# First layer of a four-layer cross-attention kernel: head stacks on 64 partitions, scores as products over 64-row tiles of the array

**Profile.** How to read it: one execution, slowest core, us unless ns; L and a number is a source line. 1 busy time by engine, 2 the same in 40 slices (tenths; PEclk the granted TensorE clock), 3 DMA queues, 4 the chain that set the end, 5 groups by cost and what they waited for, 6 DMA issues and landing times.

```text
span 622.0 us, 12034 instructions; the slowest of 8 cores (613.8 to 622.0 us)
## 1 busy us (share of the span) xinstructions
PE 571.5 (92%) x4600; PEld 436.5 (70%) x4600; DVE 359.1 (58%) x846; ACT 359.2 (58%) x647; POOL 291.7 (47%) x269
## 2 busy tenths in 40 slices
PE   3699999999999998989998989999999979999994
PEld 2555656576677666778886666899998967777763
DVE  3176676676674354245365478753853247666877
ACT  5545567577866577546635736563433437775670
POOL 4710244265255116895413663543942124784463
PEclk9659999999999999999996999999999979999998
DMA  6893126029223534784666485062422322600001
GB/s 131 183 262 99 42 77 146 18 86 177 67 82 95 141 76 150 238 212 149 172 170 197 122 199 173 22 179 69 152 69 60 111 59 104 150 22 1 1 18 51
DMA packets 36760, 70.50 MB, mean 113 GB/s; under 512 B 6764, under 2 KB 8640, under 8 KB 35424
## 3 DMA queue, kind: packets, MB, share of 16 engines
q1 hardware_dynamic: 34544, 57.94, 35.5%
q10 hardware_dynamic: 2160, 11.80, 5.6%
HBM read 51.22 MB, written 16.25 MB: 108 GB/s over the span
## 4 chain that ended last, share of the span: by engine, by line
PE 68%; ACT 9%; DMA 8%; POOL 7%; issue 3%; DVE 2%; SPq 2%; DVEq 0%; ACTq 0%
PE jobs L292 18%; PE attended L719 14%; PE scores_t L686 9%; PE scores L640 8%; PE scores_t L292 7%; PE scores L292 4%; PE attended L292 4%; ACT probs L897 3%; DMA weights_a_raw<-w_wq 3%; PE scores_t L681 2%; PE scores_t L659 2%; DMA key_stack<-bounce 2%; DMA query_stack<-bounce 1%; DVE minus_max L1115 1%; DMA mask_bytes<-key_mask 1%
## 5 line engine op out<-in xcount | busy, mean ns | idle before, releaser
L897 ACT ACTIVATE probs<-scores_t 128x512 f32<-128x512 f32 x256 | 146.3, 599 | 90.0 <-PE scores_t L686 84.4
L1115 DVE TENSOR_REDUCE minus_max<-scores 128x1 fp32r<-128x512 f32 (+1 forms) x192 | 126.9, 686 | 89.3 <-PE scores L640 88.5
L640 PE MATMUL scores<-key_stack,query_stack 97*128 97x512 f32 (+2 forms) x384 | 113.4, 356 | 7.4 <-DVE minus_max L1115 3.7
L686 PE MATMUL scores_t<-query_stack,key_stack 101*128 101x256 f32 (+1 forms) x512 | 111.7, 304 | 6.6 <-ACT probs L897 3.9
L686 PEld LDWEIGHTS scores_t<-query_stack,key_stack 101*128 101x128 f32 (+1 forms) x512 | 87.9, 194 | 42.3 <-ACT probs L897 14.9
L640 PEld LDWEIGHTS scores<-key_stack,query_stack 97*128 97x128 f32 (+1 forms) x384 | 66.6, 198 | 29.7 <-DVE minus_max L1115 15.9
L719 PE MATMUL attended<-probs,values 128*32 128x256 f32 x1024 | 69.6, 390 | 2.8 <-ACT probs L897 2.5
L1105 DVE CUSTOM_DVE_ANT_0 scores<-scores,mask_clamped 128x256 f32<-128x256 f32 x128 | 51.5, 449 | 28.8 <-PE scores L640 28.3
L1399 POOL TENSOR_TENSOR natural<-natural 128x512 fp32r<-128x512 f32 (+1 forms) x28 | 35.1, 1253 | 59.4 <-ACT natural L960 43.9
L1414 POOL TENSOR_TENSOR probs_halved<-probs 128x512 f32<-128x512 f32 x32 | 41.2, 1296 | 31.3 <-PE attended L719 21.4
L719 PE MATMUL attended<-probs,ones 128*32 128x256 f32 x768 | 52.0, 389 | 0.0
(11 more groups left out here) (186 smaller groups left out, 1016.6 us busy)
## 6 DMA issues: line engine op xcount, KB each, us to landing
bounce<-natural SPq DMA_DIRECT2D x28, 512.0 KB, 3.6
query_stack<-bounce SPq DMA_DIRECT2D x48, 256.0 KB, 5.1
key_stack<-bounce SPq DMA_DIRECT2D x24, 256.0 KB, 5.4
ff_chunk_raw<-w_fc SPq DMA_DIRECT2D x16, 256.0 KB, 3.5
ff_chunk_raw<-w_proj SPq DMA_DIRECT2D x16, 256.0 KB, 3.4
key_stack<-bounce SPq DMA_DIRECT2D x24, 128.0 KB, 4.7
ctx_raw<-ctx SPq DMA_DIRECT2D x4, 512.0 KB, 4.7
weights_b_raw<-w_wk ACTq DMA_DIRECT2D x2, 1024.0 KB, 6.4
```

The lines of the kernel that those rows point to most:

```text
L640: last = pe.matmul(SB[:, n % 2, i * layer.keys:(i + 1) * layer.keys], stack_q(u, depth, qt, q0 + i * P, P), keys, start=True, stop=True)
L686: last = pe.matmul(bank[:, kk * TOK:(kk + 1) * TOK], KS[0:layer.depth, par, blk, (k % 2) * P:(k % 2 + 1) * P], stack_q(u, layer.depth, qt, ...
L897: act.activation(PR[:, steps[u, s] % 2, j, :], AB[:, v % 2, :], ACT.Exp, scale=layer.scale).then_inc(act_done, 1)
L1115: dve.tensor_reduce(dst, src, AX.X, ALU.max, negate=True).then_inc(maxima_done, 1)
```

**Old kernel.**

- time, median of 3 runs (lowest to highest): 625.53 us (625.46 to 629.28)
- profiled execution: its time, its span: 624.0 us, 622.0 us (slowest core)
- spans of the 8 cores: 613.8 to 622.0 us
- PE busy, x4600: 571.5 us (92%)
- weight loads (PEld): 436.5 us (70%)
- VectorE (DVE): 359.1 us (58%)
- ScalarE (ACT): 359.2 us (58%)
- GpSimd (POOL): 291.7 us (47%)
- chain that ended last: PE 68%; ACT 9%; DMA 8%; POOL 7%; issue 3%
- HBM: 108 GB/s over the span

**Reference program.**

```python
# layer 0: x, kv are (2, 256, 512) on a core; h = 16 heads, d = 16
q = einsum('oc,bct->bot', Wq, x) + bq      # reshaped to (b, 16, 512, 16)
k = einsum('oc,bct->bot', Wk, kv) + bk     # reshaped to (b, 16, 16, 512)
v = einsum('oc,bct->bot', Wv, kv) + bv
attn = softmax(where(kv_mask, einsum('bhqd,bhdk->bhqk', q * 0.25, k), -inf))
mean = attn @ v;  ex2 = attn @ (v * v);  std = sqrt(relu(ex2 - mean * mean))
out = (masked_instance_norm(x) * std + mean) * mask
# layers 1 and 2: 16 heads of 32, 256 keys; then a feed-forward block; layer 3: 32 query heads on 8 key heads of 16
```

**Modification.** In the first layer each head's stack has 64 partitions: the stack of an even head lies on partitions 0 to 63, that of an odd head on 64 to 127, and both `scores` and `scores_t` contract over 64 rows. Within each half, rows 0 to 31 and 48 to 63 hold the parts, row 32 the mask, row 33 the maxima. Key stacks take 8 slots instead of 16. The order of the four `scores` of a step becomes head, next head, head, next head. The maxima of a step pair are turned by four products instead of two, and copied by two activations over 2 partitions instead of one over 5. The moves of a query stack become six of 16 rows and two of one row, where they were three of 32 rows; the mask row is moved twice. The one-hot rows, which the second layer still uses, are written after the last units of the first. The plan of times is a new one.

```diff
--- before.py
+++ after.py
@@ -15,6 +15,8 @@
 DM = 512
 BANK = 512
 ROW1 = 96
+TILE = 64
+ROW0 = 32
 NEG = -1.0e30
 INNER = 2048
 HT = INNER // P
@@ -41,9 +43,10 @@
         self.scale = scale
         self.ahead = row_steps + 1
         self.halved = name == 3
-
-
-L0 = Layer(0, DM, 8, 2, 2, 2, 4, 1, 0.25)
+        self.paired = name == 0
+
+
+L0 = Layer(0, DM, 8, 2, 2, 1, 1, 2, 0.25)
 L1 = Layer(1, TOK, 4, 1, 1, 4, 4, 1, 32 ** -0.5)
 L2 = Layer(2, TOK, 4, 1, 1, 4, 4, 1, 32 ** -0.5)
 L3 = Layer(3, TOK, 8, 1, 2, 1, 2, 2, 1.0)
@@ -69,17 +72,22 @@
 def key_slot(layer, head):
 
     if layer.name == 0:
-        return head
+        return head // 2
     if layer.name == 3:
         return 8 * (head // 4) + 2 * (head % 2) + (head // 2) % 2
     return 8 * (head // 8) + 2 * (head % 4) + (head // 4) % 2
 
 
+def tile_rows(head):
+
+    return slice(TILE * (head % 2), TILE * (head % 2) + TILE)
+
+
 def scored(layer, s, j):
 
     if layer.name == 0:
-        p, h = s // 2, 2 * (s % 2) + j // 2
-        return 2 * (p // 2) + h // 2, (p % 2) * TOK + (j % 2) * P, 4 * (p // 2) + h
+        p, h = s // 2, 2 * (s % 2) + j % 2
+        return 2 * (p // 2) + s % 2, (p % 2) * TOK + j // 2 * P, 4 * (p // 2) + h
     if layer.name == 3:
         return 2 * s + j // 2, 0, 2 * (s // 2) + j % 2
     return 4 * s + j, 0, 4 * s + j
@@ -101,116 +109,116 @@
 
 
 PLAN = {
-    0: dict(at=7.4838, lead=10.58, rows=1.69, attend=[5.4, 6.83], normal=[4.7879, 7.5842, 9.136]),
...
-    4: dict(at=142.9018, lead=5.9171, rows=1.78, attend=[5.8988, 5.8998], normal=[3.4243, 3.86, 4.2091]),
...
+    0: dict(at=8.916, lead=10.5522, rows=1.69, attend=[5.4, 6.83], normal=[4.7727, 7.5408, 9.136]),
...
+    4: dict(at=144.6203, lead=5.9171, rows=0.5973, attend=[5.8988, 5.8998], normal=[1.8341, 3.0832, 4.2091]),
...
 }
 
 
 EVENTS = [
...
-    (-73.4796, "onehot", 0, 0), (-67.5514, "stacks", 0), (-66.793, "split_ctx", 0), (-52.7664, "consts", 0), (-51.6583, "WS", "w0", 0),
...
+    (-45.0004, "norm_mask", 0), (-42.2055, "unit_rows", 0, 0), (-41.6276, "J", 0, "K"), (-41.2256, "J", 0, "Q"),
...
+    (120.6159, "WS", "q1", 3), (120.9074, "stack", 4, "K0"), (121.2351, "P", 4, "K1"), (121.4387, "WS", "q1", 1), (121.6153, "ln_stats", 5),
+    (121.7874, "WS", "q1", 0), (122.2517, "J", 4, "K1"), (122.7403, "onehot", 0, 0), (123.3259, "onehot", 0, 2), (123.6259, "onehot", 0, 3),
...
...
@@ -421,13 +429,14 @@
     PS = pl.new("probs_halved", [P, 4, TOK], F32, xn_at)
     PS3 = pl.new("probs_halved_3", [P, 4, TOK], F32, c_at)
     NM3 = pl.new("minus_max_3", [P, 2, 2, 2, P], F32R, xn_at)
+    NM0 = pl.new("minus_max_0", [P, 2, 2, 2, TILE + ROW0 + 2], F32R, SBUF_BASE + (16 + 8) * 1024)
     BV = pl.new("value_bias", [P, DM], F32)
     BO = pl.new("out_bias", [P, DM], F32)
     RC = pl.new("reciprocals", [P, TOK], F32)
     RT = pl.new("reciprocals_turned", [P, 16], F32)
     IDF = pl.new("ident", [P, P], F32)
     IDR = pl.new("ident_r", [P, P], F32R)
-    NM = pl.new("minus_max", [P, 2, 1, 2, L0.depth], F32R)
+    NM = pl.new("minus_max", [P, 2, 1, 2, L1.depth], F32R)
     mr_at = pl.at
     MRR = pl.new("mask_row", [P, DM], F32R)
     MRF = pl.new("mask_row_f", [P, TOK], F32, mr_at + 1024)
...
@@ -487,7 +496,7 @@
     def minus_max(u, s):
         layer = UNITS[u][0]
         n = row_sets[u, s // layer.row_steps] % 2
-        return (NM3 if layer.name == 3 else NM)[:, n]
+        return {0: NM0, 3: NM3}.get(layer.name, NM)[:, n]
 
     def ctx_part(u, h):
 
...
@@ -574,7 +584,7 @@
 
     def mask_moves(u):
 
-        return 16 * (u // 2 + 1) + (16 if UNITS[u][0].name == 3 else 0)
+        return 16 * sum(2 if UNITS[v][0].name in (0, 3) else 1 for v in range(u % 2, u + 1, 2))
 
     def split_dst(u, job):
 
@@ -614,13 +624,13 @@
     with nc.Block() as block:
         @block.tensor
         def _(pe):
-            def stack_q(u, depth, qt, q0, n):
+            def stack_q(u, rows, qt, q0, n):
                 par = u % 2
                 if UNITS[u][0].name == 0:
                     qt = 2 * qt + q0 // TOK
                 elif UNITS[u][0].name != 3:
                     qt = key_slot(UNITS[u][0], qt)
-                return QS[0:depth, par, qt, q0 % TOK:q0 % TOK + n]
+                return QS[rows, par, qt, q0 % TOK:q0 % TOK + n]
 
             def do_scores(u, s, j):
 
@@ -633,12 +643,12 @@
                     pe.wait_ge(ff_done, 2)
                 qt, q0, head = scored(layer, s, j)
                 slot = key_slot(layer, head)
-                depth = ROW1 + (layer.name != 3)
-                keys = (KS[0:depth, u % 2, 2 * slot:2 * slot + 2, :].rearrange("p a n -> p (a n)")
-                        if layer.name == 0 else KS[0:depth, u % 2, slot, :])
+                rows = tile_rows(head) if layer.paired else slice(0, ROW1 + (layer.name != 3))
+                keys = (KS[rows, u % 2, 2 * slot:2 * slot + 2, :].rearrange("p a n -> p (a n)")
+                        if layer.name == 0 else KS[rows, u % 2, slot, :])
                 for i in range(BANK // layer.keys):
                     last = pe.matmul(SB[:, n % 2, i * layer.keys:(i + 1) * layer.keys],
-                                     stack_q(u, depth, qt, q0 + i * P, P), keys, start=True, stop=True)
+                                     stack_q(u, rows, qt, q0 + i * P, P), keys, start=True, stop=True)
                 last.then_inc(scores_ready, 1)
 
             def ab_free(op):
...
@@ -675,6 +685,7 @@
                 qt, q0, head, k0 = transposed(layer, s, j)
                 slot = key_slot(layer, head)
                 par = u % 2
+                rows = tile_rows(head) if layer.paired else slice(0, layer.depth)
                 masked = layer.name == 3
                 if masked and not filled:
                     for h in (HI, LO):
@@ -683,8 +694,8 @@
                 for kk in range(2):
                     k = k0 + kk
                     blk = 2 * slot + k // 2 if layer.name == 0 else slot
-                    last = pe.matmul(bank[:, kk * TOK:(kk + 1) * TOK], KS[0:layer.depth, par, blk, (k % 2) * P:(k % 2 + 1) * P],
-                                     stack_q(u, layer.depth, qt, q0, TOK), start=not masked, stop=not masked or kk == 1,
+                    last = pe.matmul(bank[:, kk * TOK:(kk + 1) * TOK], KS[rows, par, blk, (k % 2) * P:(k % 2 + 1) * P],
+                                     stack_q(u, rows, qt, q0, TOK), start=not masked, stop=not masked or kk == 1,
                                      skip_group_check=filled)
                 last.then_inc(act_ready, 1)
 
@@ -853,11 +864,12 @@
                 pe.wait_ge(m_moved[u % 2], mask_moves(u))
                 if u < 2:
                     pe.wait_ge(stack_ones, u + 1)
-                    pe.wait_ge(onehot_done, 4 * u + 4)
+                    pe.wait_ge(unit_rows_done, 2 * u + 2)
                     pe.wait_ge(consts_set, 1)
                     pe.wait_ge(identr_done, 1)
                 if u in (4, 5):
                     pe.wait_ge(stack_ones, u - 1)
+                    pe.wait_ge(onehot_done, 4 * (u - 3))
                 if name == 3:
                     pe.wait_ge(mk_lo, u - 7)
 
@@ -910,10 +922,15 @@
                 act.wait_ge(act_ready, v + 1)
                 qt, q0 = transposed(layer, s, 0)[:2]
                 bank = AB[ROW1:layer.depth, v % 2, :]
-                if layer.name == 0:
+                if layer.paired:
                     slot = 2 * qt + q0 // TOK
-                    dst = QS[ROW1:layer.depth, u % 2, slot:slot + 3:2, :]
-                elif layer.name == 3:
+                    for first in (ROW0, TILE + ROW0):
+                        rows = slice(first, first + 2)
+                        last = act.activation(QS[rows, u % 2, slot:slot + 3:2, :],
+                                              AB[rows, v % 2, :].rearrange("p (t n) -> p t n", t=2), ACT.Copy)
+                    last.then_inc(act_done, 1)
+                    return
+                if layer.name == 3:
                     dst = QS[ROW1:layer.depth, u % 2, qt:qt + 2, :]
                 else:
                     slot = key_slot(layer, qt)
@@ -1041,11 +1058,19 @@
                 if n + 1 == fc_banks[HT - 1]:
                     act.activation(ST8[:, 9:10], ST8[:, 8:9], ACT.Exp, scale=0.0)
 
+            def do_unit_rows(par, t):
+
+                act.wait_ge(ident_done, 3)
+                act.wait_ge(stack_zeroed, par + 1)
+                rows, column = slice(TILE * t + ROW0, TILE * t + ROW0 + 2), 4 * (1 - t)
+                act.activation(KS[rows, par, 0:8, :], OHF[rows, column:column + 1].unsqueeze(2).to_broadcast([2, 8, TOK]),
+                               ACT.Copy).then_inc(unit_rows_done, 1)
+
             def do_onehot(par, r):
 
-                act.wait_ge(ident_done, 2)
-                dst = KS[ROW1:L0.depth, par, :, :].rearrange("p (a r f) n -> p a r (f n)", a=2, r=4)[:, :, r, :]
-                src = OHF[ROW1:L0.depth, r:r + 1].unsqueeze(2).to_broadcast([L0.depth - ROW1, 2, 2 * TOK])
```

(105 more changed lines are left out.)

27 lines of the change are left out of this document (6 added, 21 removed), and 142 rows, old and new, of the table EVENTS.

**Effect.** New time over old: 1.0397, so slower.

| | before | after |
|---|---|---|
| time, median of 4 runs (lowest to highest) | 626.57 us (625.46 to 629.28) | 651.4 us (650.71 to 653.93) |
| ratio, 95% interval | 1 | 1.0397 (1.0351 to 1.0444) |
| profiled execution: spans of the cores | 613.8 to 622.0 us | 640.0 to 648.9 us |
| mean granted clock of the cores | 0.961 to 0.977 | 0.941 to 0.951 |
| PE, ACT, DVE busy | 571.5, 359.2, 359.1 us | 582.1, 377.1, 368.1 us |

The kernel became 4% slower. The page after shows its core, slice by slice; the line PEclk is the granted clock in tenths. Behind it stands the same line of the kernel before, whose slices are 15.6 us long.

A forecast was written before the change was run, and what follows sets the result against it. TensorE was taken to bound the kernel through most of the first layer; 10 us saved at the array and 2 at the start, against 9 or 10 added, made it about 3 us faster: 622 us, range 609 to 634.

The forecast's parts named there:

- The overlap: First layer: second half of a scores_t runs beside the scores, 0.2 us per half step; 13 us at most, ten likelier.
- Changing between tile shapes: First layer's 16 row blocks of maxima: untiled between tiled products, perhaps 0.1 us each; with 0.24 for two more products, 5 us.
- The start: Before the first layer: more moves delay the first query stack about 1.5 us; moved onehot activations and smaller memsets return about 2.
- The second copy of the maxima: First layer: two activations of 590 ns, the second needed before the next scores_t; partly hidden behind attended products, 2 us.
- The strongest way to the other side: First layer: the two row tiles do not overlap in this order, only rows, copies and moves remain: 634 us.

**Why the prediction was wrong.**

The first layer is worked in four units; a unit's time runs from the last `probs` of the one before to its own last. `scores` and `scores_t` are the two products of queries and keys, `probs` the exponential that ScalarE takes of `scores_t`, and `attended` the product of `probs` with the values. The prediction was 622 us, in a range of 609 to 634; the kernel took 651.4 us, 1.0397 times the time before (1.0351 to 1.0444).

**The main cause: the contraction over 64 rows kept TensorE at its lower clock in the first unit.** The prediction took its durations of TensorE from stretches at full clock and had no term for the clock: this is the first step that failed. The change spent 27.1 us of the first unit at the granted clock 0.5 (1.2 GHz) where the kernel before spent 4.8, and the unit took 49.5 us for 38.4 (medians of the cores). With the changed kernel's products contracting over all 128 rows again, and everything else of the change left in, the clock came back (2.5 us at the lower level), the unit took 39.4 us and the ratio fell from 1.0397 to 1.0264. With the kernel before cut to 64 rows and nothing else changed, the first unit ran at the lower level from end to end on all cores, 63.7 us, and the kernel took 662.3 us for 627.1. So a third of the loss, some 8 us of 25, comes back when the rows do, although the overlap of tiles is lost with them; it is the largest single cause that the runs separate. In the unit itself it is everything: 22.3 us more at half the clock are worth 11.2 us at full clock, an estimate, and the unit lost 11.1. The later units did not suffer in the same way: with 64 rows in the kernel before, units 2 and 3 had no time at the lower level. The first unit comes out of a start in which the slowest core of each kernel sits at 0.59 from 20 to 40 us, so what the short products did is keep the clock from rising; once up, it mostly stayed up.

The Trainium skill, "TensorE: Matmul & The Clock Gate", section "What's actually happening", says that the clock is throttled by default and that activity releases it. The trace agrees only in part: with 64 rows TensorE was busy 20.00 of 20 us in three windows running and was granted 0.50, so that matmuls without a gap did not bring the higher level here; with 97 and 101 rows in the same script they did. The measurement decides.

**The overlap: right that it happens, wrong in what it pays.** The prediction let the second half of a `scores_t` run beside the `scores` of the other row tile, 0.2 us in each half step, 10 us in all, and took all of it off the path because TensorE was busy all the time. The trace shows starts 0.01 us apart. From the ninth `probs` of the second unit to the last of the third, on the cores that had full clock throughout, the distances from one `scores` or `scores_t` matmul to a next one of either kind come to 18.1 us a core for 24.6 before (sums of start-to-start distances in the traces): 6.5 us saved. The whole stretch took 71.8 us for 73.0, and the third unit 42.0 for 42.1. The rest is found again in the stretch: 2.6 us more from `attended` to the next `scores_t` (6.3 for 3.7), 1.5 more around the turned maxima, 0.9 more among projections and from them to `scores` (10.3 for 9.4), 0.4 more from the score products to `attended` or a projection (7.9 for 7.5). The first of these is 12 steps, of which three are longer than the 0.31 us that each took before. Two took 0.75 us; TensorE waits there for the doubled copy of the maxima, 0.7 us in all. The third took 2.0 us, and is a wait of 1.6 us for `probs`, behind `moments` and two table loads of 1.28 us on ScalarE, which the new order places six `probs` later. It is there without any overlap too (1.8 us with products over all 128 rows). With the old order, in the kernel before and in the changed one, the wait there is 0.9 to 1.1 us and stands before the turned maxima, and none of the twelve steps took over 0.75 us. So most of the 2.6 us is the order of the work and not the copy. The waits of TensorE in 45 us at full clock (who waited for what: us in total, times, longest), before from 115 to 160 us and changed from 120 to 165 us:

```profile
PE attended L719 <- ACT probs L897: 0.5, 1, 0.5
PE scores L640 <- DMA key_stack<-bounce: 0.3, 1, 0.3
PE scores_t L686 <- ACT probs L897: 0.3, 1, 0.3
PE scores_t L659 <- ACT probs L897: 0.2, 1, 0.2
```

```profile
PE scores_t L697 <- ACT probs L909: 1.6, 1, 1.6
PE attended L730 <- ACT probs L909: 1.5, 2, 0.8
PE scores_t L697 <- ACT query_stack L929: 0.7, 2, 0.4
PE scores_t L669 <- ACT probs L909: 0.5, 1, 0.5
```

For `probs` 3.6 us instead of 1.0. What the tiles themselves are worth shows beside the changed kernel with products over all 128 rows, where none can overlap. At full clock the second unit took 44.7 us with tiles for 46.9 without, the third 42.0 for 42.8, and the fourth 55.7 (on the one core that had full clock in it) for 55.6. That is 2.9 us in three units, where 10 us in four gives 7.5. The failed step is that busy TensorE was taken to turn each saved distance into time: a product that comes sooner can meet an activation that does not.

**Changing between tile shapes** was put at 0.1 us for each block of maxima, and the two products more at 0.24. The six blocks of the stretch cost 1.5 us more, 0.25 each, where 0.34 were given. The size of a change was right (0.09 us), the count too small. In the same stretch the median distance from a `scores_t` to the projection behind it rose from 0.118 to 0.207 us, and from the maxima to `scores` from 0.089 to 0.179: projections between 64-row products pay it, not only the maxima. The kernel before with 64-row products, whose script is otherwise its own, took 1.1 us more in the third unit at full clock. The Trainium skill, "TensorEngine Tiling (Array Packing)", section "Key Properties", says that a change of tiling mode drains TensorE; distances that are 0.09 us longer at each change agree with it.

**The new order of the later layers** had no term either. The prediction looked at the first layer and the passage behind it. Units 5 to 9 took 354.6 us for 347.2, although nothing in them is changed but their order; with their old order put back into the changed kernel they took 347.0. The whole kernel gained less than half of that, 0.0054 of the ratio (1.0343, 1.0293 to 1.0393), which the intervals do not separate from nothing; the unit before them then took 3.3 us more.

**The start** was mis-sized. Five issues more at 0.6 us are 3.0 us, not 1.5: the first `scores` of the query stack began at 33.56 us for 31.14 (in the slowest core of each), 2.4 us later where 1.5 were given and 2 were to be regained. The first `probs` came 3.2 us later (41.0 for 37.8, medians of the cores), with 18.1 us at the lower clock before it for 13.5; with all 128 rows it was 17.2, so the row count is not the reason here. The query stack's eight moves are issued one behind the other, from 21.84 to 26.1 us. The chain of the changed kernel in that stretch (start, duration, what):

```profile
21.84 0.63 SPq L1647
22.52 0.58 SPq L1647
23.14 0.58 SPq L1657
...
25.64 7.43 DMA query_stack<-bounce
33.07 0.49 issue
33.56 0.81 PE scores L650 x2
```

No memset and no writing of one-hot rows stands on this chain, so the 2 us that smaller ones were to give back did not show.

**The second copy of the maxima** was put at 2 us. Without it the kernel took 652.08 us, ratio 1.0384 (1.0337 to 1.0432): within the interval of the change. At full clock the third unit took 41.4 us for 42.0 and the fourth 55.4 for 55.7. That fits 2 us in four units and does not prove them.

**The strongest way to the other side**, no overlap at all, ended at 634 us, and was not what happened: the tiles overlapped and the time was 17 us above it. With products over all 128 rows, where nothing overlaps, the kernel took 644.2 us, still 10 above it.

What stays open is half of the loss: with the clock of the first unit and the order of the later layers both put back, and the overlap of tiles given up, the kernel is still 2.0% (1.6 to 2.4%) slower. By the stages 4.8 us of it lie in the start, 1.1 in the first unit and 9.6 in the four behind it. Twice the products and copies for the maxima, the moves and the one-hot rows before the second layer are all in there; apart from the half microsecond a unit for the second copy no run separates them. Nor is it shown why the fourth unit takes 4 us more even in the kernel before with 64 rows.

**What to carry to other kernels.**

Before products are cut to part of the array's rows, read the clock of the stretch that runs into them: where the granted clock was low at the entry, here 0.59, the shorter products kept it low, and that cost more than the overlap of tiles gave. Products that run side by side save less time than their sequence gets shorter: beside the same kernel with products over all rows, the score products' sequence was 5.8 us shorter (18.1 for 23.9) and the stretch 3.0 (71.8 for 74.8). Compare units only at like clocks: the fourth unit took 55.4 us for 57.2 by medians and 55.4 for 55.7 at full clock. Judge a new order of work by stages: one that was made for an altered layer cost 7 us in layers that were not altered.

**What was not expected of the hardware.**

The granted clock did not follow the busy time of TensorE alone. In the kernel before, products over 97 and 101 rows, with the same script, left the lower level within the first unit (4.8 us there); with 64 rows they stayed at 0.50 for 63.7 us at 20.00 us busy of 20. In two tiles that partly overlap, as in the change, the unit had 15.8 to 40.7 us at the lower level, differently on each core. A core's time therefore spread from 44.4 to 54.9 us in this unit, although all cores run the same program; with all 128 rows the spread was 39.0 to 39.9 us.
